# Joining the first layer's output stage with the second layer's head: search of chunk 0 ahead of the units, query weights loaded during the recurrence

## The chip, the cores and the metric

One core of one Trainium2 chip runs the kernel, in one launch, in f32 with a few f16 and integer tables. The metric is the device time of the launch in microseconds (us).

## What is computed

Two layers on 2048 tokens of 128 features (2 sequences of 1024). In each, a layer norm feeds a mixer and a feed-forward part in parallel. Only the end of layer 0's mixer and the start of its feed-forward part matter here:

```python
# end of the mixer: both directions, y is the recurrence's gated output
fh = rmsnorm(y_fwd @ outproj_fwd.T + xn, normf)
bh = rmsnorm(y_bwd @ outproj_bwd.T + flip(xn), normf)
attn = fh + flip(bh)
# feed-forward: product-key memory, 8 heads, 32 x 32 keys, 8 picked
xb  = batchnorm(xn) * gamma + beta
sim = einsum(xb @ w_q.T, keys)            # 2 x 8 x 32 scores a token
s, i = top_k(sim, 8); scores, pk = top_k(all pairs, 8); idx = picked numbers
o = gelu(xn . key_in[idx]) * softmax(scores)
x1 = x + attn + sum(o * key_out[idx])     # then layer 1 on x1
```

## The kernel before, in words

The program is four parts, one after the other, each a block of its own with one instruction list for each engine. Between blocks every engine waits for all others, and the queue of SP (the engine that issues the DMAs) waits for its own last DMAs.

`mamba_prepare` normalizes x, transposes it to `xnT` (features by tokens) and computes what the recurrence reads. A **unit** is one sequence in one direction, so there are four (u = 0 to 3; b = u // 2 is the sequence, d = u % 2 the direction). Line 138 loads x into `t["x"]`, where it stays until the output stage; lines 139 to 146 load the weights, among them `outw` and `normf` for that stage.

`mamba_core` is the recurrence: 128 steps k of 1024 tokens, 32 to a unit; four steps make a group g, so a unit has 8 groups. For each step PE transposes products into PSUM, ACT makes the decay, DVE scans (L587), POOL multiplies by the readout `cb` (L625), PE sums up (L531), and DVE multiplies the result by the gate in `zs` (L594). SP loads the readouts by L464 and the residual's input for the next unit by L470, in the order of its list.

`mamba_out`, lines 628 to 716, is the output stage. PE makes for each unit eight PSUM tiles of 128 tokens, each the sum of `xnT` and two products with `outw` (L665, L668), for the backward direction from a reversed copy `yb` (L677, ACT). ACT sums the squares (L685) and takes the root (L689). DVE makes the reciprocal (L706), scales a forward unit in one instruction (L708) and a backward one in eight that add (L711), then multiplies by `normf` (L714) and adds to x (L716). SP stores each sequence's x1 in DRAM (L653), and the block ends when both stores have landed (L654).

`memory_and_second_layer` does the memory and layer 1 in 4 chunks of 512 tokens. SP loads `wq` and `keysT` (L877), the expert tables `kinT` and `ko` (L879) and layer 1's weights (L881), then x1 of chunk 0 (L886). The **head** is what runs before the loop over chunks:

- PE folds `wq` and `keysT` into `weff` (16 products, L1558) once both are loaded. `wq` and `keysT` lie in the memory that `rone` takes later.
- DVE takes the batch norm's statistics of `xnT` (L1374 to L1389), ACT applies them to chunk 0 (`normed(0)`, L948, gives `xb`), and PE makes the scores of four token groups (`similar(0, g)`, L1428).
- DVE searches: `find(0, g)` takes the best 8 and their places for 16 rows of each group (L1075, L1082), then come the cells, their best (L1118, L1127) and `choose` (L1133 to L1136).
- PE and ACT make `dense(0, 0, CC)` (L1435, L954), eight products with `kinT` and their Gelu. ACT's list has the Sigmoid of `a_col` (L1030) and this ahead of the Sqrt of `coef` (L1033) and the softmax's Exp (L966, `exponentials(0)`).
- DVE: `select` (L1159 to L1180), `indices` (L1186 to L1193), `columns` and `rows` (L1202; rows writes `rone`), `weighted` (L1222 to L1230), with `turn(0)` on PE in between. Then it searches chunk 1 (`find(1, g)` and its cells), and chunk 0's loop begins, whose scatter (L1459) reads `cw` and `rone`.

Each list is written out by hand, so an instruction that waits holds up everything behind it on its engine. The head's order on DVE before the change is:

```python
for g in range(TG):
    find(0, g)
numbers(0, link)
...
choose(0, link, after)
dve.wait_ge(a_ok, 1)
...
select(0, first)
indices(0, first)
columns(0, first)
rows(0, PAIRS * P)
weighted(0, first)
```

Of the kernel before, what the change touches and what calls it, by code (L numbers as in the profile page):

```python
# [7 lines left out]
F32 = mybir.dt.float32  # L8
BF16 = mybir.dt.bfloat16
F16 = mybir.dt.float16  # L10
# [5 lines left out]
P = 128  # L16
# [28 lines left out]
def mamba_prepare(nc, io, t, m):  # L45
# [4 lines left out]
    with ExitStack() as ctx:  # L50
# [19 lines left out]
        dtb = sb("dtb", [P, DIRS, HV])  # L70
        xc = sb("xc", [P, 2, HV, L])
# [25 lines left out]
        N_W = 13  # L97
# [37 lines left out]
        with nc.Block() as block:  # L135
            @block.sync
            def _(sp):
                sp.dma_start(t["x"][:], io["x"].rearrange("(n p) d -> p n d", p=P)).then_inc(x_in, 16)
                for dst, src in ((inw, "inprojT"), (norm, "norm"), (convw, "convw"), (convb, "convb"),
                                 (xpw, "xprojT"), (dtw, "dtwT"), (dtb, "dtb"), (m["Au"], "Alog"), (m["Du"], "Dp"),  # L140
                                 (m["outw"], "outprojT")):
                    sp.dma_start(dst[:], io[src]).then_inc(w_in, 16)
                sp.dma_start(m["normf"][:], io["normf"].to_broadcast([P, D])).then_inc(w_in, 16)
# [117 lines left out]
            def _(dve):  # L261
# [12 lines left out]
                for n in range(NB):  # L274
                    last = nc.vector.bn_stats(stats[:, n], t["x"][:, n])
# [7 lines left out]
                for n in range(NB):  # L283
                    nc.vector.tensor_scalar(xn[:, n], t["x"][:, n], mv[:, n, 0:1], rstd[:, n:n + 1],
                                            ALU.subtract, ALU.mult).then_inc(xn_ok, 1)
# [124 lines left out]
def mamba_core(nc, io, t, m):  # L410

    with ExitStack() as ctx:
# [16 lines left out]

        dtr_in = [sem(f"dtr_in{q}") for q in range(QE)]  # L430
# [20 lines left out]
        with nc.Block() as block:  # L451
            @block.sync
            def _(sp):
# [174 lines left out]
def mamba_out(nc, io, t, m):  # L628

    with ExitStack() as ctx:  # L630
        def sb(name, shape, dt=F32):
            return ctx.enter_context(nc.sbuf_tensor(name, shape, dt))

        def sem(name):
            return ctx.enter_context(nc.semaphore(name))

        v = sb("v", [P, B, LB, D])
        sq_junk = sb("sq_junk2", [P, D])
        yb = sb("yb", [P, B, HV, L])
        ms = sb("ms", [P, UNITS, LB])  # L640
        reg = [ctx.enter_context(nc.psum_tensor(f"out_ps{i}", [P, LB, D], F32)) for i in range(UNITS)]
        o_ok, yb_ok, ssq_ok, ms_ok, sd_ok, step_ok, x1_ok = (
            sem(n) for n in ("o_ok", "yb_ok", "ssq_ok2", "ms_ok2", "sd_ok2", "out_step", "x1_ok"))

        x1_out = sem("x1_out")

        with nc.Block() as block:
            @block.sync
            def _(sp):
                for b in range(B):  # L650
                    sp.wait_ge(x1_ok, b + 1)
                    dst = io["scr_x1"].rearrange("(n p) d -> p n d", p=P)[:, b * LB:(b + 1) * LB, :]
                    sp.dma_start(dst, t["x"][:, b * LB:(b + 1) * LB]).then_inc(x1_out, 16)  # L653
                sp.wait_ge(x1_out, 16 * B)  # L654

            @block.tensor
            def _(pe):
                for u in range(UNITS):
                    b, d = u // DIRS, u % DIRS
                    if d == 1:  # L660
                        pe.wait_ge(yb_ok, HV * (b + 1))
                    for n in range(LB):

                        c0 = b * L + n * P
                        nc.tensor.matmul(reg[u][:, n, :], t["xnT"][:, c0:c0 + P], t["ident"][:], start=True, stop=False)  # L665
                        for h in range(HV):
                            y = m["zs"][:, u, h, :] if d == 0 else yb[:, b, h, :]
                            last = nc.tensor.matmul(reg[u][:, n, :], y[:, n * P:(n + 1) * P], m["outw"][:, d, h, :],  # L668
                                                    start=False, stop=(h == HV - 1))
                    last.then_inc(o_ok, 1)  # L670

            @block.scalar
            def _(act):
                def turn(b):

                    for h in range(HV):
                        nc.scalar.activation(yb[:, b, h, :], m["zs"][:, DIRS * b + 1, h, ::-1], ACT.Copy).then_inc(yb_ok, 1)  # L677

                turn(0)
                for u in range(UNITS):  # L680
                    act.wait_ge(o_ok, u + 1)
                    for n in range(LB):
                        if u or n:
                            act.wait_ge(ssq_ok, LB * u + n)
                        nc.scalar.activation(sq_junk[:], reg[u][:, n, :], ACT.Square, accum_out=ms[:, u, n:n + 1]).then_inc(ssq_ok, 1)  # L685
                    if u == 0:
                        turn(1)
                    act.wait_ge(ms_ok, u + 1)
                    nc.scalar.activation(ms[:, u], ms[:, u], ACT.Sqrt).then_inc(sd_ok, 1)  # L689

            @block.vector
            def _(dve):
                count = [0]

                def chain(ins):

                    ins.then_inc(step_ok, 1)
                    count[0] += 1
                    dve.wait_ge(step_ok, count[0])

                for u in range(UNITS):
                    b, d = u // DIRS, u % DIRS
                    dve.wait_ge(ssq_ok, LB * (u + 1))
                    nc.vector.tensor_scalar(ms[:, u], ms[:, u], 1.0 / D, EPS, ALU.mult, ALU.add).then_inc(ms_ok, 1)
                    dve.wait_ge(sd_ok, u + 1)
                    chain(nc.vector.reciprocal(ms[:, u], ms[:, u]))  # L706
                    if d == 0:
                        chain(nc.vector.tensor_tensor(v[:, b], reg[u][:], ms[:, u, :, None].to_broadcast([P, LB, D]), ALU.mult))  # L708
                        continue
                    for n in range(LB):  # L710
                        last = nc.vector.scalar_tensor_tensor(out=v[:, b, n], in0=reg[u][:, n, :], scalar=ms[:, u, n:n + 1], in1=v[:, b, n],  # L711
                                                              op0=ALU.mult, op1=ALU.add)
                    chain(last)
                    chain(nc.vector.tensor_tensor(v[:, b], v[:, b], m["normf"][:, None, :].to_broadcast([P, LB, D]), ALU.mult))  # L714
                    x = t["x"][:, b * LB:(b + 1) * LB]
                    nc.vector.tensor_tensor(x, x, v[:, b], ALU.add).then_inc(x1_ok, 1)  # L716

# [36 lines left out]
def memory_and_second_layer(nc, io, t, m):  # L754
# [5 lines left out]
    with ExitStack() as ctx:  # L760
# [26 lines left out]
        rone = sb("rone", [P, PAIRS * P, RR], F16)  # L787
# [12 lines left out]
        wide = rone[:].rearrange("p t r -> p (t r)").bitcast(F32)  # L800
        wq = wide[:, 0:16 * D].rearrange("p (a d) -> p a d", a=16)
        keysT = wide[:, 16 * D:16 * (D + NK)].rearrange("p (a k) -> p a k", a=16)

# [45 lines left out]
        ybank = [yps[:], sim[1][:].rearrange("p (n d) -> p n d", d=D)]  # L849
        GI, GA, GB = 3, 2, 4  # L850

        k_in, e_in, w_in, p_in, out_ok = sem("k_in"), sem("e_in"), sem("l1_w_in"), sem("p_in"), sem("l1_out_ok")
# [20 lines left out]
        with nc.Block() as block:  # L873
            @block.sync
            def _(sp):
                for dst, src in ((wq, "wq"), (keysT, "keysT")):
                    sp.dma_start(dst, io[src]).then_inc(k_in, 16)  # L877
# [10 lines left out]

                load(0)
# [54 lines left out]
            def _(act):  # L944
# [77 lines left out]

                act.wait_ge(bn_ok, 1)
                nc.scalar.activation(bsc[:, 0:1], bsc[:, 0:1], ACT.Sqrt).then_inc(bsd_ok, 1)
                act.wait_ge(weff_mm, 1)
                nc.scalar.activation(weff[:], sim[0][:], ACT.Copy).then_inc(weff_ok, 1)
# [16 lines left out]
            def _(dve):  # L1043
# [169 lines left out]
                def rows(first, last):  # L1213

                    for t0 in range(first, last, RPIECE):
                        one_hot(rone[:], RR, rb, t0, t0 + RPIECE)
# [155 lines left out]

                for k in range(T // CH):
# [16 lines left out]
                dve.wait_ge(e_in, 16 * 2)  # L1390
                nc.vector.tensor_scalar(ko[:], ko[:], 1.0 / WSCALE, None, ALU.mult).then_inc(ko_ok, 1)
# [12 lines left out]

                dve.wait_ge(a_ok, 1)
# [281 lines left out]
```

## Time and profile before

| | |
|---|---|
| median of 3 runs | 1087.49 us (1087.26 to 1087.87) |
| the profiled execution | 1088.3 us |
| its span, first to last instruction | 1086.5 us |
| busy in the span | PE 855.2, DVE 824.1, ACT 625.6, POOL 533.9 us |
| TensorE's granted clock, mean | 0.898 |

The profiled execution took 1.8 us more than its span, and 0.8 us more than the median of the runs. In the rows below, times are us from the start of the span unless they are marked ns; PE is TensorE's matmuls, PEld its weight loads, DVE VectorE, ACT ScalarE, POOL GpSimd, SPq the queue of SP. The granted clock is a share of 2.4 GHz, so 0.50 is 1.2 GHz. An f32 matmul stands in two records.

### The profile page before, as it was taken

How to read it: one execution, taken by the hardware profiler on the slowest of the kernel's cores; microseconds unless marked ns; L12 is line 12 of the kernel's file. 1: busy time of each engine (PE TensorE's matmuls, PEld its weight loads, DVE VectorE, ACT ScalarE, POOL GpSimd, SP SyncE). 2: the span in 40 equal slices, each digit the busy share in tenths (PEclk: the TensorE clock that was granted, in tenths of full speed). 3: DMA queues.
4: the chain of work that ended last, by engine and by line, in shares of the span. 5: the costliest groups of instructions: out<-in, count | busy, mean ns of one | idle time of the engine just before them, and what ended most of it. 6: DMA issues, size and time to landing. Idle time of an engine off the chain costs nothing.

```text
span 1086.5 us, 14053 instructions
## 1 busy us (share of the span) xinstructions
PE 855.2 (79%) x4736; PEld 500.2 (46%) x4736; DVE 824.1 (76%) x2200; ACT 625.6 (58%) x1118; POOL 533.9 (49%) x314
## 2 busy tenths in 40 slices
PE   2777738889888889877432179997999889997998
PEld 2223324444444444437310064656645654675565
DVE  5566548999999999974489969998798979932021
ACT  4366779999999999945120026442464146522452
POOL 0022207999998998970000242584084526561332
PEclk9888858999999999999565579999899999997799
DMA  3124224244153251200700000000000000000000
GB/s 86 41 95 142 80 81 113 59 113 121 49 126 97 59 136 39 60 0 21 290 1 0 1 2 1 1 1 23 1 0 1 22 2 0 1 22 2 0 1 11
DMA packets 22002, 51.55 MB, mean 47 GB/s; under 512 B 3903, under 2 KB 10978, under 8 KB 21546
## 3 DMA queue, kind: packets, MB, share of 16 engines
q1 hardware_dynamic: 21929, 50.66, 15.8%
q8 instruction: 37, 0.61, 0.2%
q14 instruction: 36, 0.29, 0.1%
HBM read 39.90 MB, written 10.75 MB: 47 GB/s over the span
## 4 chain that ended last, share of the span: by engine, by line
PE 27%; DVE 19%; ACT 2%; POOL 2%; issue 1%; DMA 0%; SPq 0%; DVEq 0%; ACTq 0%
PE hps L1477 5%; DVE rone L1202 4%; PE sps L1477 4%; DVE i L1082 4%; PE yps L1468 3%; PE sim L1496 2%; PE yps L1496 2%; DVE s L1075 2%; POOL hid L914 2%; PE sps L1435 2%; PE sps L1459 1%; DVE sm L1143 1%; ACT ev L962 1%; PE yps L1494 1%; PE sim L1494 1%
## 5 line engine op out<-in xcount | busy, mean ns | idle before, releaser
L625 POOL TENSOR_TENSOR hc<-hst,cb 128x1024 f32<-128x1024 f32 x128 | 300.0, 2372 | 50.9 <-DVE hst L587 49.8
L587 DVE TENSOR_TENSOR_SCAN hst<-dA,dbx 128x1024 f32<-128x1024 f32 x128 | 286.0, 2271 | 8.0 <-ACT dA L569 5.3
L914 POOL TENSOR_TENSOR hid<-hid,h 128x512 f32<-128x512 f32 x88 | 139.9, 1601 | 198.1 <-ACT h L984 197.9
L558 ACT ACTIVATE prod<-uT,BT 128x256 f32<-128x256 f32 x442 | 188.4, 494 | 3.3 <-PE dbx L507 2.9
L507 PEld LDWEIGHTS dbx<-ident,prod 128*128 128x128 f32 x1024 | 112.6, 143 | 147.8 <-DVE hst L587 90.6
L507 PE MATMUL dbx<-ident,prod 128*128 128x128 f32 x1024 | 142.3, 283 | 41.1 <-DVE hst L587 27.0
L569 ACT ACTIVATE dA<-dtr,Au 128x1024 f32<-128x1024 f32 x128 | 145.4, 1137 | 1.2 <-DVE hst L587 1.0
L531 PE MATMUL yps<-hc,red 128*64 128x512 f32 x512 | 139.1, 623 | 3.4 <-POOL hc L625 3.4
L1202 DVE TENSOR_TENSOR rone<-ecell,iota_r 128x2048 f16<-128x2048 f16 x64 | 104.0, 1698 | 0.0
L1477 PE MATMUL hps<-x2T,w 128*128 128x512 f32 x176 | 87.0, 618 | 1.0 <-ACT h L984 0.9
L1477 PE MATMUL sps<-x2T,w 128*128 128x512 f32 x176 | 84.3, 601 | 0.7 <-ACT h L984 0.7
L933 POOL TENSOR_TENSOR cw<-cw,wp 128x1024 f16<-128x1024 f16 x16 | 30.3, 1921 | 86.1 <-DVE cw L1230 86.1
L190 POOL TENSOR_TENSOR u_t<-dt_t,xc 128x1024 f32<-128x1024 f32 x6 | 16.7, 2799 | 112.4 <-DVE dt_t L347 112.4
L962 ACT ACTIVATE ev<-sps 128x256 f32<-128x256 f32 x64 | 24.5, 383 | 81.6 <-PE sps L1459 79.8
L922 POOL TENSOR_TENSOR gg<-sm,gg 128x256 f32<-128x256 f32 x64 | 45.6, 729 | 48.5 <-DVE sm L1143 48.4
L1459 PE MATMUL sps<-cw,rone 128*128 128x32 f16 x1024 | 41.4, 200 | 27.9 <-DVE sm L1143 27.8
L983 ACT ACTIVATE hid<-sps 128x512 f32<-128x512 f32 x44 | 26.3, 597 | 62.1 <-PE sps L1477 53.0
L1477 PEld LDWEIGHTS hps<-x2T,w 128*128 128x128 f32 x176 | 33.6, 196 | 44.7 <-issue 31.3
L1477 PEld LDWEIGHTS sps<-x2T,w 128*128 128x128 f32 x176 | 33.5, 194 | 44.0 <-issue 30.7
L983 ACT ACTIVATE hid<-hps 128x512 f32<-128x512 f32 x44 | 26.3, 598 | 46.4 <-PE hps L1477 36.3
L1459 PEld LDWEIGHTS sps<-cw,rone 128*128 128x128 f16 x1024 | 36.3, 103 | 34.3 <-DVE sm L1143 31.9
L1496 PE MATMUL yps<-w,hid 128*128 128x128 f32 x320 | 44.2, 285 | 0.0
(241 smaller groups left out, 1418.4 us busy)
## 6 DMA issues: line engine op xcount, KB each, us to landing
cb<-scr_c SPq DMA_DIRECT2D x64, 256.0 KB, 4.0
dtr<-scr_dt SPq DMA_DIRECT2D x32, 256.0 KB, 5.5
scr_xc<-xc SPq DMA_DIRECT2D x8, 512.0 KB, 3.6
scr_dt<-dt_t SPq DMA_DIRECT2D x8, 512.0 KB, 4.6
xch<-scr_xc SPq DMA_DIRECT2D x8, 512.0 KB, 4.6
w<-w_dram SPq DMA_DIRECT2D x1, 2816.0 KB
w<-w_dram SPq DMA_DIRECT2D x1, 1408.0 KB
scr_x<-x SPq DMA_DIRECT2D x2, 512.0 KB, 3.2
```

What stands on the lines that cost most here:

```text
L507: last = nc.tensor.transpose(dbx[k % 2][:, n * P:(n + 1) * P], prod[:, g % NP, n, q].rearrange("t i e -> t (i e)"), t["ident"][:])
L531: last = nc.tensor.matmul(yps[q // 2][E64 * j:E64 * j + E64, cols], m["red"][:], hc[:, (k + j) % NHC, cols], start=False, stop=(p == NPAIR ...
L558: ins = nc.scalar.activation(out, u_, ACT.Copy, scale=b_)
L569: nc.scalar.activation(dA[:, k % NA], m["dtr"][:, q], ACT.Exp, scale=m["Au"][:, u, QE * p + q:QE * p + q + 1]).then_inc(dA_ok, 1)
L587: nc.vector.tensor_tensor_scan(hst[:, k % NH], dA[:, k % NA], dbx[k % 2][:], 0.0, ALU.mult, ALU.add).then_inc(scan_ok, 1)
L625: nc.gpsimd.tensor_tensor(hc[:, k % NHC], hst[:, k % NH], cb[:, g % NC_], ALU.mult).then_inc(hc_ok, 1)
L914: nc.gpsimd.tensor_tensor(h, h, h3[:, i % 2], ALU.mult).then_inc(hid_ok, 1)
L983: nc.scalar.activation(hid[:, i % TILES], hbank[i % 2][0], ACT.Silu)
L1202: return nc.vector.tensor_tensor(out, idx[:, t0:t1, None, :].to_broadcast([P, t1 - t0, half, 2]), iota_r[:, 0:cols].rearrange("p (c x) -> ...
L1459: last = nc.tensor.matmul(sps[k % 2][:, :, :, :, s].rearrange("r w b c -> r (w b c)"), rone[:, tok], cw[:, tok].rearrange("p w c -> p (w c ...
L1477: ins = nc.tensor.matmul(hbank[i % 2][w], w13[:, w, p, k * P:(k + 1) * P], x2T[:], start=True, stop=True)
L1496: last = nc.tensor.matmul(ybank[q][:, g], hid[:, k, blk], w2[:, p, k], start=False, stop=(k == tile0 + FULL - 1))
```

## The change

`mamba_out` goes. Its work becomes part of `memory_and_second_layer`'s block:

- One buffer `wide` of 64 KB a partition lives through all parts. It holds `zs`, `uT`, then `wq`, `keysT`, `outw` and `normf` over `uT` of units 0 and 1, `yb` over that of unit 2, x over that of unit 3, and at last `rone`, now an f16 view of it.
- `wq`, `keysT`, `outw` and `normf` are loaded by SP in the recurrence, ahead of group 17 (second group of unit 2). `mamba_prepare` loads x into a buffer of its own, and the new block loads x again.
- PE's list: `weff` (in `yps`), `similar(0, 0..2)`, unit 0, `similar(0, 3)`, units 1 to 3, `turn(0)`, `dense(0)`, `similar(1, g)`. Units take turns on two pairs of PSUM banks, so unit u from 2 on waits for `v_ok`, the scaling of unit u - 2.
- ACT's list: reversed copy, batch norm's root, `weff`, `xb`, squares of units 0 and 1, reversed copy, Exp of the softmax, roots of units 0 and 1, squares and roots of units 2 and 3, `weights(0)`, Sigmoid, `normed(1)`, `dense(0)`, root of `coef`.
- DVE's list: statistics, search of chunk 0 up to `choose`, units 0 and 1, `select`, units 2 and 3, `indices`, `columns`, a wait until x1 is stored, `rows`, `weighted`, then the scaling of `ko` and the two small operations for `coef`, then the search of chunk 1.

The diff's core:

```diff
 mamba_prepare, @block.sync
-                sp.dma_start(t["x"][:], io["x"].rearrange("(n p) d -> p n d", p=P)).then_inc(x_in, 16)
+                sp.dma_start(x0[:], io["x"].rearrange("(n p) d -> p n d", p=P)).then_inc(x_in, 16)
...
-                                 (m["outw"], "outprojT")):
...
-                sp.dma_start(m["normf"][:], io["normf"].to_broadcast([P, D])).then_inc(w_in, 16)
 mamba_core, @block.sync
                 for g in range(GALL):
                     u, p = g // NPAIR, g % NPAIR
+                    if g == 2 * NPAIR + 1:
+                        sp.wait_ge(dbx_ok, 2 * KU)
+                        for name, src in (("wq", io["wq"]), ("keysT", io["keysT"]), ("outw", io["outprojT"]),
+                                          ("normf", io["normf"].to_broadcast([P, D]))):
+                            sp.dma_start(m[name], src).then_inc(k_in, 16)
...
+                sp.wait_ge(k_in, 16 * 4)
-def mamba_out(nc, io, t, m):
...
 memory_and_second_layer
-        rone = sb("rone", [P, PAIRS * P, RR], F16)
+        rone = m["wide"][:].bitcast(F16).rearrange("p (t r) -> p t r", r=RR)
+        v = hid[:, 0:4].rearrange("p a c -> p (a c)").rearrange("p (b n d) -> p b n d", b=B, n=LB)
+        obank = [[sim[0][:], sim[1][:]], flat]
 @block.sync
-                for dst, src in ((wq, "wq"), (keysT, "keysT")):
-                    sp.dma_start(dst, io[src]).then_inc(k_in, 16)
+                sp.dma_start(m["x"], io["x"].rearrange("(n p) d -> p n d", p=P)).then_inc(x_in, 16)
...
+                for b in range(B):
+                    sp.wait_ge(x1_ok, b + 1)
+                    sp.dma_start(io["scr_x1"].rearrange("(n p) d -> p n d", p=P)[:, b * LB:(b + 1) * LB, :],
+                                 m["x"][:, b * LB:(b + 1) * LB]).then_inc(x1_out, 16)
+                sp.wait_ge(x1_out, 16 * B)
                 load(0)
 @block.scalar
+                backward(0)
                 act.wait_ge(bn_ok, 1)
...
                 normed(0)
+                squares(0)
+                squares(1)
+                backward(1)
+                exponentials(0)
+                deviation(0)
+                deviation(1)
+                squares(2)
+                squares(3)
+                deviation(2)
+                deviation(3)
+                weights(0)
                 act.wait_ge(w_in, W_ALL)
                 nc.scalar.activation(a_col[:], a_col[:], ACT.Sigmoid).then_inc(a_ok, 1)
+                act.wait_ge(sim_ok, TG)
+                normed(1)
                 dense(0, 0, CC)
...
-                exponentials(0)
-                weights(0)
-                act.wait_ge(sim_ok, TG)
-                normed(1)
 @block.vector
+                def scaled(u):
+                    b, d = u // DIRS, u % DIRS
+                    dve.wait_ge(sdm_ok, u + 1)
+                    chain(nc.vector.reciprocal(ms[:, u], ms[:, u]))
+                    if d == 0:
+                        for k in range(2):
...
+                        last.then_inc(v_ok, 1)
+                        return
...
-                dve.wait_ge(e_in, 16 * 2)
-                nc.vector.tensor_scalar(ko[:], ko[:], 1.0 / WSCALE, None, ALU.mult).then_inc(ko_ok, 1)
                 dve.wait_ge(const_ok, 3)
...
                 choose(0, link, after)
+                means(0)
+                means(1)
+                scaled(0)
+                scaled(1)
+                select(0, first)
+                means(2)
+                means(3)
+                scaled(2)
+                scaled(3)
+                indices(0, first)
+                columns(0, first)
+                dve.wait_ge(x1_out, 16 * B)
+                rows(0, PAIRS * P)
+                weighted(0, first)
+                dve.wait_ge(e_in, 16 * 2)
+                nc.vector.tensor_scalar(ko[:], ko[:], 1.0 / WSCALE, None, ALU.mult).then_inc(ko_ok, 1)
                 dve.wait_ge(a_ok, 1)
...
-                select(0, first)
-                indices(0, first)
-                columns(0, first)
-                rows(0, PAIRS * P)
-                weighted(0, first)
 @block.tensor
-                pe.wait_ge(k_in, 16 * 2)
...
+                for g in range(TG - 1):
+                    similar(0, g)
+                unit(0)
+                similar(0, TG - 1)
+                unit(1)
+                unit(2)
+                unit(3)
+                turn(0)
+                pe.wait_ge(e_in, 16 * 2)
+                pe.wait_ge(v_ok, UNITS)
+                pe.wait_ge(ei_ok, 1)
+                pe.wait_ge(hi_ok, 2)
+                dense(0, 0, CC)
+                pe.wait_ge(g_ok, CC)
                 for g in range(TG):
+                    similar(1, g)
```

## Rows read from the trace of the kernel before

**Rows 1.** Busy us of engines by stage: length, PE, PEld, DVE, ACT, POOL, granted clock, DMA.
```profile
486.81:521.27 34.46, 21.68 (x192) 21.52 (x192) 13.07 (x31) 17.68 (x73) 0.00 (x0) 0.88 0.11 31
521.27:537.56 16.29, 9.19 (x35) 8.05 (x36) 4.43 (x17) 2.78 (x4) 0.38 (x3) 0.50 0.94 365
537.56:566.70 29.14, 14.13 (x22) 4.96 (x21) 28.79 (x312) 6.87 (x11) 0.00 (x0) 0.66 0.13 49
566.70:607.72 41.02, 5.72 (x10) 2.48 (x10) 37.09 (x45) 4.30 (x7) 0.00 (x0) 0.56 0.00 0
```

**Rows 2.** Chain of waits, 521 to 704: start us, us, what.
```profile
521.72 5.13 DMA rone<-keysT_dram
...
526.89 7.05 PE sim L1558 x32
...
535.41 2.06 PE trps L1428 x2
...
542.13 0.05 DVE mark L1066
...
569.36 0.43 DVE zr L1159
...
578.19 2.83 DVE wp L1180
...
582.27 0.43 DVE cw L1186
...
586.48 18.16 DVE rone L1202 x16
...
607.77 0.07 DVE mark L1066
...
675.96 27.81 DVE rone L1202 x16
```

**Rows 3.** Timeline of the output stage, DVE and ACT: start us, us, instruction.
```profile
485.59 1.22 DVE L594 TENSOR_TENSOR zs<-yps,zs 128x1024 f32<-128x1024 f32 x1 [4.81 <-PE yps L531]
...
487.33 2.00 ACT L677 ACTIVATE yb<-zs 128x1024 f32<-128x1024 f32 x2 [13.68 <-PEq L451]
...
499.84 1.22 DVE L708 TENSOR_TENSOR v<-out_ps,ms 128x1024 f32<-128x1024 f32 x1
```

**Rows 4.** Waits of SP's queue, 318 to 345 and 500 to 530: total, times, longest.
```profile
SPq L470 <- PE yps L518: 13.5, 1, 13.5
...
SPq L647 <- DMA scr_x<-x: 2.8, 1, 2.8
```

**Rows 5.** Timeline, start of the kernel and head, DVE and ACT.
```profile
16.58 0.87 DVE L289 TENSOR_SCALAR inw<-inw,norm 128x512 f32<-128x512 f32 x2
...
524.36 0.20 ACT L1024 ACTIVATE bsc<-bsc 128x1 f32<-128x1 f32 x1 [11.61 <-DVE bsc L1377]
...
525.36 0.16 DVE L1389 TENSOR_TENSOR bsc<-beta,bsc 128x1 f32<-128x1 f32 x1
...
529.54 0.69 DVE L1391 TENSOR_SCALAR ko<-ko 128x1024 f32<-128x1024 f32 x1 [4.02 <-DMA ko<-ko_dram]
...
567.61 1.28 ACT L966 ACT_TABLE_LOAD   x1
568.91 0.42 ACT L966 ACTIVATE sc<-sc 128x256 f32<-128x256 f32 x1
```

**Rows 6.** Costliest groups of the page, those of `rows`.
```profile
L1202 DVE TENSOR_TENSOR rone<-ecell,iota_r 128x2048 f16<-128x2048 f16 x64 | 104.0, 1698 | 0.0
```

**Rows 7.** Stretches with granted clock (last columns: clock, DMA share, GB/s).
```profile
486.00:488.00 2.00, 0.65 (x6) 0.68 (x7) 0.81 (x1) 0.67 (x1) 0.00 (x0) 1.00 0.00 0
...
530.00:533.95 3.95, 3.93 (x19) 3.79 (x18) 0.23 (x1) 0.00 (x0) 0.00 (x0) 0.50 1.04 430
555.67:560.90 5.23, 5.23 (x6) 2.16 (x7) 5.12 (x44) 1.19 (x2) 0.00 (x0) 0.50 0.00 0
560.90:563.00 2.10, 2.10 (x6) 1.02 (x5) 2.10 (x29) 1.29 (x3) 0.00 (x0) 0.96 0.01 4
```

More of the change, by code:

```diff
@@ L274, in _ @@
                 for n in range(NB):
-                    last = nc.vector.bn_stats(stats[:, n], t["x"][:, n])
+                    last = nc.vector.bn_stats(stats[:, n], x0[:, n])
                 after(step(last))
@@ L625, in _ @@
                     nc.gpsimd.tensor_tensor(hc[:, k % NHC], hst[:, k % NH], cb[:, g % NC_], ALU.mult).then_inc(hc_ok, 1)
-def mamba_out(nc, io, t, m):
[L630 to L716, printed above, removed]
@@ L1021, in chunk, with backward, squares, deviation @@
                     act.wait_ge(hid_ok, HT * (j + 1))
+                def backward(b):
+                    if b:
+                        act.wait_ge(o_ok, DIRS * b)
+                    for h in range(HV):
+                        nc.scalar.activation(m["yb"][:, h, :], m["zs"][:, DIRS * b + 1, h, ::-1], ACT.Copy).then_inc(yb_ok, 1)
+                def squares(u):
+                    act.wait_ge(o_ok, u + 1)
+                    for n in range(LB):
+                        if u or n:
+                            act.wait_ge(ssq_ok, LB * u + n)
+                        nc.scalar.activation(sq_junk, mixed_out(u, n), ACT.Square, accum_out=ms[:, u, n:n + 1]).then_inc(ssq_ok, 1)
+                def deviation(u):
+                    act.wait_ge(ms_ok, u + 1)
+                    nc.scalar.activation(ms[:, u], ms[:, u], ACT.Sqrt).then_inc(sdm_ok, 1)
+                backward(0)
                 act.wait_ge(bn_ok, 1)
@@ L1215, in rows @@
                     for t0 in range(first, last, RPIECE):
-                        one_hot(rone[:], RR, rb, t0, t0 + RPIECE)
+                        one_hot(rone, RR, rb, t0, t0 + RPIECE)
                 def weighted(n, made):
@@ L1371, in chunk, with means @@
                     assert made2[0] == LINKS, made2
+                def means(u):
+                    dve.wait_ge(ssq_ok, LB * (u + 1))
+                    nc.vector.tensor_scalar(ms[:, u], ms[:, u], 1.0 / D, EPS, ALU.mult, ALU.add).then_inc(ms_ok, 1)
+                def scaled(u):
[4 more added lines that the diff above has]
+                        for k in range(2):
+                            out = v[:, b, HB * k:HB * k + HB]
+                            last = nc.vector.tensor_tensor(out, obank[u % 2][k].rearrange("p (n d) -> p n d", d=D),
+                                                           ms[:, u, HB * k:HB * k + HB, None].to_broadcast([P, HB, D]), ALU.mult)
+                        last.then_inc(v_ok, 1)
+                        return
+                    dve.wait_ge(v_ok, u)
+                    for n in range(LB):
+                        last = nc.vector.scalar_tensor_tensor(out=v[:, b, n], in0=mixed_out(u, n), scalar=ms[:, u, n:n + 1], in1=v[:, b, n],
+                                                              op0=ALU.mult, op1=ALU.add)
+                    last.then_inc(v_ok, 1)
+                    dve.wait_ge(v_ok, u + 1)
+                    chain(nc.vector.tensor_tensor(v[:, b], v[:, b], m["normf"][:, None, :].to_broadcast([P, LB, D]), ALU.mult))
+                    if b == 0:
+                        dve.wait_ge(x_in, 16)
+                    x = m["x"][:, b * LB:(b + 1) * LB]
+                    nc.vector.tensor_tensor(x, x, v[:, b], ALU.add).then_inc(x1_ok, 1)
                 for k in range(T // CH):
@@ L1554, in chunk, with unit @@
                     last.then_inc(at_mm, 1)
-                pe.wait_ge(k_in, 16 * 2)
+                def unit(u):
+                    b, d = u // DIRS, u % DIRS
+                    if d == 1:
+                        pe.wait_ge(yb_ok, HV * (b + 1))
+                    if u >= 2:
+                        pe.wait_ge(v_ok, u - 1)
+                    for n in range(LB):
+                        c0 = b * L + n * P
+                        nc.tensor.matmul(mixed_out(u, n), t["xnT"][:, c0:c0 + P], t["ident"][:], start=True, stop=False)
+                        for h in range(HV):
+                            y = m["zs"][:, u, h, :] if d == 0 else m["yb"][:, h, :]
+                            last = nc.tensor.matmul(mixed_out(u, n), y[:, n * P:(n + 1) * P], m["outw"][:, d, h, :],
+                                                    start=False, stop=(h == HV - 1))
+                    last.then_inc(o_ok, 1)
+                bank = yps[:].rearrange("p n d -> p (n d)")
                 for a in range(16):
-                    last = nc.tensor.matmul(sim[0][:, a * NK:(a + 1) * NK], wq[:, a], keysT[:, a], start=True, stop=True)
+                    last = nc.tensor.matmul(bank[:, a * NK:(a + 1) * NK], m["wq"][:, a], m["keysT"][:, a], start=True, stop=True)
                 last.then_inc(weff_mm, 1)
                 pe.wait_ge(weff_ok, 1)
+                for g in range(TG - 1):
[12 more added lines that the diff above has]
+                pe.wait_ge(g_ok, CC)
                 for g in range(TG):
-                    similar(0, g)
-                pe.wait_ge(e_in, 16 * 2)
-                pe.wait_ge(top_ok, TG)
-                dense(0, 0, CC)
+                    similar(1, g)
                 pe.wait_ge(w_in, W_ALL)
                 pe.wait_ge(ko_ok, 1)
-                turn(0)
-                pe.wait_ge(ei_ok, 1)
-                pe.wait_ge(hi_ok, 2)
-                for g in range(TG):
-                    similar(1, g)
                 for j in range(STEPS):
@@ L1621, in program, with part @@
         m["gamma"], m["beta"] = sb("gamma", [D, 1]), sb("beta", [D, 1])
+        m["wide"] = wide = sb("wide", [P, PAIRS * P * RR // 2])
+        def part(first, shape, names):
+            size = int(np.prod(shape))
+            axes = dict(zip(names.split(), shape))
+            flat = wide[:, first:first + size]
+            return flat if len(shape) == 1 else flat.rearrange(f"p ({names}) -> p {names}", **axes)
+        m["zs"] = part(0, (UNITS, HV, L), "u h l")
+        m["uT"] = part(8192, (UNITS, LB, E), "u n e")
+        m["wq"] = part(8192, (16, D), "a d")
+        m["keysT"] = part(10240, (16, NK), "a k")
+        m["outw"] = part(10752, (DIRS, HV, D), "s h d")
+        m["normf"] = part(11264, (D,), "d")
+        m["yb"] = part(12288, (HV, L), "h l")
+        m["x"] = part(14336, (NB, D), "n d")
         with ExitStack() as mctx:
@@ L1624, in mb @@
                 return mctx.enter_context(nc.sbuf_tensor(name, shape, dt))
-            m["outw"] = mb("outw", [P, DIRS, HV, D])
-            m["normf"] = mb("normf", [P, D])
-            t["x"] = mb("x", [P, NB, D])
             m["Au"] = mb("Au", [P, UNITS, NPAIR * QE])
```

26 lines of the change are left out of this document (15 added, 11 removed).

## The prediction

> **What bounds the kernel now.** I looked first at the busy time of each engine by stage [rows 1]. From the recurrence's end to the search (486.81 to 537.56) DVE is busy 13.07 us of 34.46 and then 4.43 of 16.29. From there it is busy all but 0.35 us of the search, and 37.09 of 41.02 us up to the search of chunk 1. Then I read the chain of waits [rows 2]. It runs through the load of `keysT`, `weff` on PE and the first scores to DVE at 537.56, and from there it is DVE's list, with short crossings to ACT and PE, up to the search of chunk 1 at 607.77. So the stretch that this change reorders is 120.96 us, from the last gate product (L594, which ends at 486.81 [rows 3]) to 607.77. What follows is the same code and starts from that search, so I count the gain there and let the rest shift with it.
>
> **Loads in the recurrence: nothing.** Ahead of group 17 SP issues `wq`, `keysT`, `outw` and `normf`, 1.6 MB. The wait on `dbx_ok` holds up only SP's list behind it: the residual's input and the readout of group 19, for which PE and POOL wait. In that stretch SP sat 13.5 us waiting for the residual products [rows 4]. At the 430 GB/s of the head's loads [rows 7] the four take about 3.7 us and fit inside. If that cover were gone, the readouts would come up to 3.7 us late. A gain is excluded, as this stretch only gets more to do.
>
> **Two loads fewer at the start: nothing.** DVE scales the first weights at 16.58 with no wait ahead of it [rows 5], so they had landed. The second load of x (1 MB, about 2.4 us at the same rate) has until DVE's first addition to x, some 40 us later.
>
> **From the last gate product to the search: 9.2 us in place of 50.75.** The stage's drain, the block boundary and the 5.13 us load on the chain go; the units move behind the search. What is left is three engines' short lists. ACT: as now, it starts at 487.33, with the reversed copy of 2.00 [rows 3]; then a table load of 1.28 [rows 5] and the batch norm's root, at 490.6. DVE's statistics need 3.1 us (from the old block's start at 521.27 to the root at 524.36 [rows 1, 5]) and are ready just ahead of that. From the root to the shift's end took 1.16 us (524.36 to 525.52 [rows 5]): 491.8. `xb` 0.84 and the first scores, half of the 2.06 us that they took at 1.2 GHz [rows 2], give a search at 493.9: 7.1 us, the lower end. It asks that `weff` runs at 2.4 GHz and ends by 490.9. At 1.2 GHz `weff` takes its 7.05 us again, to 494.4, and 3.6 us of `weff` copy, `xb` and scores (533.95 to 537.56 [rows 2]) follow: 498.0, or 11.2 us. The granted clock is 1.00 where this block starts, but it stayed at 0.50 all through these same products before [rows 7]. The nearest rows thus disagree, and I take 9.2, half way.
>
> **Search and choose: 29.14 us, unchanged** [rows 1]. `similar(0, 3)` now has unit 0 ahead of it on PE. A unit is 21.68 / 4 = 5.42 us of PE [rows 1]. A group's search takes some 4.5 us (537.56 to 542.13 [rows 1, 2]), so the fourth starts 13.5 us after the first, and its scores are there.
>
> **Softmax's Exp and two roots: 2.05 us**, where 2.66 us lay between `choose` and `select` (566.70 to 569.36 [rows 1, 2]). The units' scaling waits for their roots, these for the Exp, and that for `choose`. Exp 0.42, table load 1.28, root 0.20 [rows 5], and 0.15 for handing over. The Exp's own table load is off this path, since ACT has nothing to do ahead of it. Behind the Exp stand ACT's other roots and `weights(0)`; DVE waits for these later.
>
> **The units on DVE: 14.0 us**, no longer beside idle time but on DVE's path. They are 13.07 us [rows 1]; two halves in place of one forward scaling, gaps between dependent instructions and a root to wait for make 14.0. Does DVE wait for PE? Unit 2 starts when DVE has scaled unit 0, about 1.5 us into its units (1.22 [rows 3] and the reciprocal). From then DVE has 5.5 us of units and 11.65 of `select` before it asks for the squares of units 2 and 3: 17.1 us. PE needs 10.84 us for both at 2.4 GHz and ACT 3.1 for the last squares (its 17.68 us less two reversed copies and a table load, by four [rows 1, 3, 5]): 13.9. PE comes to this idle, so at 1.2 GHz. If the first 5.2 us run at 1.2 GHz, as those of `dense` did [rows 7], that costs 2.6 us: 16.5, still no wait. If all of it does, PE takes 21.7, and DVE waits 7.7 us. The nearest row is `dense`, which follows the same idling: I take 0.
>
> **`select` 11.65 us** (569.36 to 581.01), **`indices` and `columns` 4.2** (582.27 to 586.48), **`rows` and `weighted` 21.3** (586.48 to 607.77), unchanged [rows 2]. The 1.26 us in which DVE waited for `turn(0)` go: PE does it during units 2 and 3.
>
> **The wait until x1 is stored: 0.** The second store is issued when `indices` begins; before, SP waited 2.8 us for it [rows 4], and DVE has 4.2 us of other work. Behind this wait stand everything in DVE's list and so POOL's weighting and PE's scatter. I give it 0 to 2 us.
>
> **`ko` and `coef`: 1.0 us.** The 0.69 us of `ko` [rows 5] lay in idle time and the two one-column operations (0.16 each [rows 5]) beside the Exp's table load; now they stand ahead of the search of chunk 1.
>
> **`dense(0)` and `similar(1, g)`: nothing.** They are now behind units 2 and 3. PE was busy 14.13 us in the whole stage that held `dense` and the scores [rows 1]; with `weights(0)` and two table loads on ACT ahead some 19 us. DVE has 4.2 + 21.3 + 1.0 = 26.5 us meanwhile.
>
> **Sum.** 9.2 + 29.14 + 2.05 + 14.0 + 11.65 + 4.2 + 21.3 + 1.0 = 92.5 us in place of 120.96: 28.4 us less. The profiled execution's 1088.3 becomes 1059.9; the median of the runs is 0.8 lower, so 1059.1.
>
> **A rule that speaks against it.** The change puts a table switch between Exp and root on DVE's path. The row shows a load of 1.28 us and the Exp 0.02 us behind it [rows 5]. The Trainium skill, page "ScalarE: Activation LUTs", section "What ACT_TABLE_LOAD costs", adds a drain of about 1.38 us to every switch; by that the result would be about 1060.5, an estimate from that page. No row here shows the drain.
>
> **Rivals.**
>
> *PE stays at 1.2 GHz through the head.* For it: the clock was 0.50 through all of 521.27 to 537.56 [rows 1], `weff` included. Against it: the output stage's clock was 0.88 on average, and `dense` got it back [rows 1, 7]. Price: 2.0 for `weff`. Three scores of 2.06 and unit 0 at half speed are 17.0 us, so the fourth search is 3.5 late. Unit 1, its squares, the second reversed copy and a table load then end 34.3 us after the search's start, against 29.14 + 3.5: 1.7. Units 2 and 3 cost 7.7. In all 14.9: 1074.0. Chance 0.11.
>
> *The switch costs a further wait.* If ACT is held about as long again as the load's 1.28 us at the Exp-to-root switch, nothing on DVE can run in its place: 1060.4. The 0.02 us gap speaks against it. Chance 0.04. The skill's page above would be its reason.
>
> *`rone` as an f16 view of an f32 buffer loses DVE's speed.* That is the one that ends slower. The chain of waits holds 16 of these instructions in the head, 18.16 us, and 16 in chunk 0, 27.81 [rows 2]: 46 us. At twice the time each, 46 us come on top: 1105. It decides from 1.6 times on (28.4 / 46). Against it: the source `ecell` of the same instructions [rows 6] is already such a view. Chance 0.03.
>
> *The search doesn't come early*, because something in the new lists stands ahead of it that I missed, and the gain is eaten up by it: 1087.5. I find nothing: of the units only the first reversed copy is ahead, on ACT, and the weights have landed long before. Chance 0.02.
>
> **Numbers.** My forecast has 0.80. The lower end of the first term takes 2.1 us off, and 1 us for gaps that I put too high makes 1056. The range reaches up to 1068, for the upper end of the first term, 2 us for the store and half of the units' possible wait; beyond it lie the slow-clock case and the slower ones, 0.16 with some of the forecast's own tail below. A difference of 0.2% (2.2 us) is about what a measurement of this kernel can tell from none. Faster: 0.80 + 0.11 + 0.04 = 0.95; same 0.02; slower 0.03.
>
> **What would show it.** After the change the first MAX8 of the search stands 7 to 11 us behind the last gate product; DVE idles some 2 us between `choose` and the first reciprocal, and under 1 us ahead of those of units 2 and 3; `rows` follows `columns` without a wait; chunk 1's search starts near 579.3. The recurrence ends at 486.8 as before. I am wrong if that end moves, if DVE idles over 3 us ahead of unit 2's scaling, if one `rows` instruction of the head takes more than its 1.2 us, or if the part behind 607.77 doesn't merely shift.

## The result and the profile after

The changed kernel takes 1059.36 us (median of 4 runs, 1055.23 to 1060.30), the kernel before, run beside it, 1087.38 (1087.18 to 1087.87): a ratio of 0.9745, interval 0.9718 to 0.9773. The forecast was 1059.1. The profiled execution took 1060.22, with a span of 1058.4.

The stretch that the change reorders goes from the end of the last gate product (now L600) to chunk 1's search. Cut as in the prediction, busy time by stage (length; PE, PEld, DVE, ACT, POOL; granted clock, DMA share, GB/s) answers to [rows 1]:

```profile
486.65:496.27 9.62, 7.59 (x35) 6.49 (x36) 3.74 (x16) 4.79 (x6) 0.38 (x3) 0.62 0.83 257
496.27:525.45 29.18, 14.74 (x102) 12.11 (x101) 28.83 (x312) 9.07 (x35) 0.00 (x0) 0.79 0.36 149
525.45:553.86 28.41, 13.78 (x101) 13.38 (x102) 25.81 (x52) 9.49 (x41) 0.00 (x0) 0.74 0.09 27
553.86:580.01 26.15, 11.53 (x22) 4.49 (x22) 26.08 (x27) 9.16 (x13) 2.42 (x2) 0.76 0.08 23
```

In [rows 1] DVE was busy 17.50 us of the first 50.75. Now it idles for most of 9.62, and behind that it is busy 80.72 of 83.74. The stretch is 93.36 us in place of 120.96. The chain of waits of after shows what the parts are made of:

```profile
487.20 5.45 PE yps L1569 x32
492.68 0.60 ACT weff L973
493.27 0.71 ACT xb L874
...
494.12 2.06 PE trps L1422 x2
496.27 0.15 DVE mark L1022
...
525.52 0.18 ACT sc L892
...
525.96 1.28 ACT L967
527.25 0.22 ACT x2T L967
527.49 0.21 DVE x2T L1338
...
533.84 0.34 DVE zr L1115
...
545.40 0.09 DVE x2T L1332
545.51 0.22 ACT x2T L967
...
552.10 0.35 DVE cw L1142
...
556.22 18.16 DVE wide L1158 x16
...
577.51 0.60 DVE ko L1403
578.11 1.80 DVE coef L1405
579.94 0.15 DVE coef L1406
```

Three things are to be seen. The DMA of [rows 2] is gone, and `weff` on PE stands first. Behind the start of the search, ACT comes in twice: for the Exp with its switch to the root, and at 545.51 for 0.22 us. Everything else there is DVE's list. And `coef`, a product of one column, takes 1.80 us on the chain, where such an operation took 0.16 [rows 5]. The timeline shows what runs beside it, first DVE's instructions, then POOL's (idle time ahead and its releaser in brackets):

```profile
577.43 0.68 DVE L1403 TENSOR_SCALAR ko<-ko 128x1024 f32<-128x1024 f32 x1
578.03 1.87 DVE L1405 TENSOR_TENSOR coef<-a_col 128x1 f32<-128x1 f32 x1
579.94 0.15 DVE L1406 TENSOR_SCALAR coef<-coef 128x1 f32<-128x1 f32 x1
```

```profile
577.60 7.94 POOL L859 TENSOR_TENSOR cw<-cw,wp 128x1024 f16<-128x1024 f16 x4 [90.04 <-DVE cw L1186]
```

POOL begins its four weighting products at 577.60, 0.43 us ahead of `coef`. The first of them lasts 2.29 us, to 579.89, and `coef` ends at 579.90.

What comes behind chunk 1's search merely shifts: by 27.76 us there, by 28.1 at the end of the span.

### The profile page after: what moved, and what is told of

Its sections match the earlier page's. It is cut to its first block, busy times and chain, and to the rows that moved or that the text cites. A ratio compares the mean times of both kernels' runs of the same rounds, so it can differ in the third digit from the quotient of the medians.

```text
span 1058.4 us, 14051 instructions
## 1 busy us (share of the span) xinstructions
PE 851.2 (80%) x4736; PEld 499.3 (47%) x4736; DVE 825.2 (78%) x2202; ACT 628.3 (59%) x1120; POOL 534.6 (51%) x314
## 4 chain that ended last, share of the span: by engine, by line
PE 27%; DVE 21%; POOL 2%; ACT 2%; issue 1%; DVEq 0%; ACTq 0%
PE hps L1471 5%; DVE wide L1158 4%; PE sps L1471 4%; DVE i L1038 4%; PE yps L1462 3%; PE sim L1490 2%; PE yps L1490 2%; DVE s L1031 2%; POOL hid L840 2%; PE sps L1453 1%; DVE sm L1099 1%; PE sps L1429 1%; DVE sc L1074 1%; ACT ev L888 1%; PE yps L1488 1%
## 5 line engine op out<-in xcount | busy, mean ns | idle before, releaser
L564 ACT ACTIVATE prod<-wide,BT 128x256 f32<-128x256 f32 x442 | 188.9, 497 | 3.1 <-PE dbx L513 2.7
L1158 DVE TENSOR_TENSOR wide<-ecell,iota_r 128x2048 f16<-128x2048 f16 x64 | 104.1, 1698 | 0.0
L1453 PE MATMUL sps<-cw,wide 128*128 128x32 f16 x1024 | 41.4, 200 | 28.0 <-DVE sm L1099 27.8
L1453 PEld LDWEIGHTS sps<-cw,wide 128*128 128x128 f16 x1024 | 36.2, 102 | 34.3 <-DVE sm L1099 31.9
```

The costliest lines, as they stand in the source:

```text
L564: ins = nc.scalar.activation(out, u_, ACT.Copy, scale=b_)
L1158: return nc.vector.tensor_tensor(out, idx[:, t0:t1, None, :].to_broadcast([P, t1 - t0, half, 2]), iota_r[:, 0:cols].rearrange("p (c x) -> ...
L1453: last = nc.tensor.matmul(sps[k % 2][:, :, :, :, s].rearrange("r w b c -> r (w b c)"), rone[:, tok], cw[:, tok].rearrange("p w c -> p (w c ...
```

## The experiments

All lengths below are read from one profile each. "The stretch" is from the end of the last gate product to the first record of chunk 1's search, 93.36 in after. Medians stand beside them, but two runs of one kernel differ by up to 5 us, which the first experiment takes up; the kernel before had medians of 1087.34 to 1087.76 in the three series.

**The changed kernel once more.** No edit.

> The changed kernel once more, unaltered, for its spread (four runs gave 1055.23 to 1060.30, where the kernel before stayed within 0.69). Theory: the spread is TensorE's granted clock around the start of the block, so a run nearer 1055 shows in its profile a shorter product of the query weights than 5.45 us, a shorter last reduce, or a mean clock above 0.911, and the vector engine's rows last what they lasted. Rival: the spread is a transfer (the store that the rows wait for), and the clock rows are the same in short and long runs.

Five runs gave 1055.89 to 1059.88, median 1058.28; this profile is of the 1055.89. It is 4.3 us shorter than the first one, and only 0.7 of that lies ahead of chunk 1's search (`coef` ends at 579.40 in place of 580.09). The last reduce is shorter (1.94 us in place of 3.51), but the product of the weights is longer (5.79 in place of 5.45). The rest comes later. In the last chunk, from 941 to 1018 in the first profile, the feed-forward takes 77.11 us, here 74.85. Most of that is one wait of DVE for the 32 products of L1462 on PE, first in after, then in this run:

```profile
964.70 0.69 DVE L1193 TENSOR_TENSOR xc<-xc,yps 128x512 f32<-128x512 f32 x1 [10.15 <-PE yps L1462]
```

```profile
961.02 0.69 DVE L1193 TENSOR_TENSOR xc<-xc,yps 128x512 f32<-128x512 f32 x1 [8.53 <-PE yps L1462]
```

The products took 9.04 us at a granted clock of 0.81, here 7.41 at 1.00. Between 715 and 824, 1.6 us more arise, and there too PE is slower in the first profile: from 757.80 it needs 5.5 us at a clock of 0.62 for eight matmul records of the feed-forward, here 3.4 us at 1.00, although it had been busy without a break for the 13 us before. So the theory held for the clock as the cause and missed the place: between these two runs, most of the difference arises behind the block, and the mean clock of the whole run (0.911 in the long run, 0.909 in the short one) doesn't show it. The kernel before had such runs too (one at 1082.55 beside eight of 1085.69 to 1088.14). That is why I compare stretches, and medians only where they differ by more.

**The load back in the head.**

```diff
-   for name, src in (("wq", io["wq"]), ("keysT", io["keysT"]), ("outw", io["outprojT"]),
+   for name, src in (("outw", io["outprojT"]),
...
+   for name in ("wq", "keysT"):
+       sp.dma_start(m[name], io[name]).then_inc(kq_in, 16)
...
+   pe.wait_ge(kq_in, 16 * 2)
```

SP issues the two at the start of the block; PE's wait stands ahead of `weff`.

> Query weights and keys are loaded at the start of the block, as before the change; all else as after. Theory: the load lies on the path, because the product of the weights is the first thing that the chain to the search needs. It is issued at about 487.2, takes about 5.5 us, the product then starts near 493 at the lower clock (7.05 us in the profile before) and the search starts near 503 in place of 496.27: +7 us, near 1066. Rival: the load is hidden by the statistics of the normalisation (bsc ready at 491.54), and only 2 to 3 us are lost, near 1062.

The median is 1064.14 (1061.27 to 1067.53). The timeline of PE:

```profile
490.14 7.04 PE L1573 MATMUL yps<-wide 128*128 128x32 f32 x32 [7.36 <-DMA wide<-keysT_dram]
```

PE waits 7.36 us for the load, and the product then runs wholly at the lower clock (0.50 in 490 to 497). The search starts 16.77 us after the last gate product in place of 9.62, and the stretch is 100.52: 7.2 longer, as the theory said (4.8 to 5.9 by the medians). The absolute times that it had guessed were 2 to 3 us late, because this execution was 2.6 us ahead already at its first scan. The recurrence itself, from the first scan to the last gate product, takes 323.37 us without the early load of these two (`outw` and `normf` stay early), 323.35 with it and 323.32 in the kernel before: the loads there cost nothing.

**The units first.**

```diff
+                for u in range(UNITS):
+                    unit(u)
...
+                for u in range(UNITS):
+                    means(u)
+                    scaled(u)
```

The first loop stands ahead of `weff` on PE, the second ahead of `find(0, g)` on DVE, and ACT's list is put in the same order.

> The units of work all go ahead of chunk 0's scores and search, on all engines; one block and the early load stay. Theory: the order is worth the wait that it fills and no more. The vector engine waits for TensorE and the scalar engine at the start, the search begins after the fourth unit near 518, and the whole comes out about 8 us longer than after, near 1067. Rival: the order is worth nothing beside the one block and the early load (within 1 us of after).

The median is 1067.18 (1066.11 to 1067.95), near the 1067 expected. The stretch is 105.70: 12.3 longer, more than the total. The search starts 35.1 us after the last gate product, later than I had guessed, because DVE waits three times for the squares; its timeline:

```profile
495.36 0.17 DVE L1332 TENSOR_SCALAR x2T<-x2T 128x8 f32<-128x8 f32 x1 [4.56 <-ACT x2T L962]
...
502.53 0.17 DVE L1332 TENSOR_SCALAR x2T<-x2T 128x8 f32<-128x8 f32 x1 [5.20 <-ACT x2T L962]
...
515.74 0.17 DVE L1332 TENSOR_SCALAR x2T<-x2T 128x8 f32<-128x8 f32 x1 [5.96 <-ACT x2T L962]
```

These waits are 15.7 us. With the search first they lie under it, so the order is worth 12.3 us of the 27.6 in this stretch. By the medians it is 7.8 to 8.9, since part is given back later. The rival, that it is worth nothing beside the one block and the early load, falls.

**No cover.**

```diff
-                select(0, first)
                 means(2)
                 means(3)
                 scaled(2)
                 scaled(3)
+                select(0, first)
```

> Units 2 and 3 of the vector engine stand ahead of the selection instead of behind it; nothing else changes. Theory: the selection is what covers TensorE's units 2 and 3 and the scalar engine's squares, whose last record ends at 545.27 while the vector engine comes to them at 545.32. Without it the vector engine idles near 11.7 us from 533.84, and chunk 1's search starts some 12 us later: near 1071. Rival: TensorE and the scalar engine are done early enough without it, and the order costs 0 to 1.3 us.

The median is 1067.48 (1066.96 to 1068.37). DVE waits for ACT's squares ahead of both means:

```profile
540.14 0.17 DVE L1332 TENSOR_SCALAR x2T<-x2T 128x8 f32<-128x8 f32 x1 [6.20 <-ACT x2T L962]
545.50 0.17 DVE L1332 TENSOR_SCALAR x2T<-x2T 128x8 f32<-128x8 f32 x1 [5.19 <-ACT x2T L962]
```

6.20 and 5.19 make 11.4, a wait of 1.21 for `turn(0)` on PE comes back, and the stretch is 105.87: 12.5 longer, as the theory said. By the medians the total is 8.1 to 9.2 longer. In this run and the one before it 1.6 us are given back between chunk 1's search and 702; the rest of the difference I did not trace. DVE goes on from the last squares at 545.50, in after at 545.32, so `select` is their whole cover, and there is none to spare.

**`ko` and `coef` early.**

```diff
                 means(1)
+                dve.wait_ge(e_in, 16 * 2)
+                nc.vector.tensor_scalar(ko[:], ko[:], 1.0 / WSCALE, None, ALU.mult).then_inc(ko_ok, 1)
                 scaled(0)
...
                 columns(0, first)
+                dve.wait_ge(a_ok, 1)
+                chain(nc.vector.tensor_tensor(coef[:], a_col[:], a_col[:], ALU.mult))
```

> The scaling of ko goes into the vector engine's wait for the exponential, and the two coef operations go ahead of the columns and rows, so that neither stands behind the weighted rows while GpSimd works on them. The stretch counted is from the end of the last gate product to the start of chunk 1's search (93.44 in after). Theory: coef took 1.87 because GpSimd's products began at 577.60; moved away it takes 0.15 as before, and ko's 0.68 is hidden: stretch near 91.2, 2.2 less. Rival: coef's length is its own in this place (a first read of a freshly loaded column), so it stays near 1.8 wherever it stands and only ko is won: 0.6 less.

**The square with one tensor input**, left where it was.

```diff
-   chain(nc.vector.tensor_tensor(coef[:], a_col[:], a_col[:], ALU.mult))
+   chain(nc.vector.tensor_scalar(coef[:], a_col[:], a_col[:, 0:1], None, ALU.mult))
```

> The square of a_col is made in the same place by the form with one tensor operand and a column as scalar, in place of a product of two tensors. Theory (an operation with two tensor inputs waits while GpSimd holds its instruction): the row falls from 1.87 to about 0.15, the stretch to about 91.7. The Trainium skill, SBUF — State Buffer, section Who interferes with whom, states the rule for two tensor inputs. Rival: any vector operation that starts there waits for GpSimd, whatever its inputs, and the row stays at 1.8.

The row of `coef` in the timeline of DVE, first in the one, then in the other:

```profile
556.23 0.15 DVE L1402 TENSOR_TENSOR coef<-a_col 128x1 f32<-128x1 f32 x1
```

```profile
578.02 0.21 DVE L1405 TENSOR_SCALAR coef<-a_col 128x1 f32<-128x1 f32 x1
```

In the second kernel POOL begins at 577.58 as in after, and DVE's operation at 578.02, in the same place. Moved, the product of two tensors takes 0.15; in place, the form with one tensor takes 0.21. Both rivals fall: it is neither the length of `coef` itself nor POOL against any operation, but POOL against this form. POOL pays as well: its first product takes 2.29 us in after and 2.30 in the second kernel, where `ko` runs beside it, and 1.92 in the first, where `ko` has been moved away. The stretches are 90.92 and 91.69, 2.4 and 1.7 less than in after, as expected; the medians 1054.19 (1051.49 to 1057.14) and 1055.99 (1052.55 to 1058.54). The Trainium skill, page "SBUF — State Buffer", has in the section on who interferes with whom the rule that would do this: a DVE operation with two inputs in SBUF and a GpSimd operation that reads SBUF lock each other out for a whole instruction. Row and rule agree.

**Idle products in the tail**, three ahead of the last reduce and one behind it.

```diff
+   pe.wait_ge(scan_ok, KALL - 1)
+   for _ in range(3):
+       nc.tensor.matmul(dbx[0][:, 0:CH], t["ident"][:], t["xnT"][:, 0:CH], start=True, stop=True)
...
+   nc.tensor.matmul(dbx[0][:, 0:CH], t["ident"][:], t["xnT"][:, 0:CH], start=True, stop=True)
```

> Three idle products of 512 columns ahead of the recurrence's last reduce and one behind it, written to a buffer that nobody reads; nothing is left out. Theory: the last reduce (3.51 with its rows at the lower clock in after) and the product of the query weights (5.45, between 3.5 and 7.05) are long because the granted clock has fallen to 0.69 in 483 to 487 and 0.74 in 487 to 491. With TensorE at work the reduce loses up to 1.6, and the search starts 7.5 to 8.5 after the last gate product in place of 9.6, no less because bsc is ready only 4.9 after it. Total 1.5 to 3 less. Rival: the clock falls all the same, and the stretch and the tail stay within 0.5.

The median is 1055.16 (1053.94 to 1057.54). The last two gate products lie 4.64 us apart, 6.19 in after, but the clock fell in 487 to 489 to 0.75, the product of the weights took 5.69, the search began 9.87 after the last gate product, and the stretch was 93.65. So the theory held for the tail and failed behind it. **`ko` and `coef` early together with the idle products** kept the clock up until the product of the weights was done:

> The edits of ko and coef put early and of the idle products together, as a version that could beat both kernels. Theory: the gains add, 2.2 and 1.5 to 3: some 4 to 5 less than after, near 1054 where after had a median of 1058 to 1059 with a spread of 5. Rival: only the part of coef and ko stays, 2.2 less.

1051.38 (1049.88 to 1052.60), ratio 0.9676 (0.9654 to 0.9698); the product of the weights 3.73, the search 8.03 after the last gate product, the stretch 89.62. Did the clock differ by the program or by the execution? Both were run again:

> The kernel of e6_warm_tail once more. In its first profile the idle products shortened the recurrence's tail (last two gate products 4.64 apart, 6.19 in after), but the clock of 487 to 489 was 0.75 and the product of the query weights took 5.69; in e7_both, with the same idle products, the clock there was 1.00 and it took 3.73. Theory: the idle products decide the tail alone, and what the clock does behind them varies between executions: the tail is again near 4.64, the product of the query weights anywhere from 3.5 to 7. Rival: e6's clock belongs to this program, and the product is again 5.5 to 5.9 with the search 9.9 after the last gate product.

> The kernel of e7_both once more, beside e6_again and e8_fill_exp_wait. Theory (the clock varies between executions): tail near 4.64, the stretch from the last gate product to chunk 1's search between 89.6 and 92. Rival (the clock belongs to the program): product of the query weights 3.73 again, the search 8.0 after the last gate product, stretch 89.6. Either way the median stays 4 to 9 under that of after.

Medians 1054.84 (1053.41 to 1059.72) and 1051.24 (1049.77 to 1053.17; ratio 0.9663, 0.9647 to 0.9679). The product of the weights in PE's timeline, idle products alone in the first run, then in the second:

```profile
486.57 5.69 PE L1573 MATMUL yps<-wide 128*128 128x32 f32 x32 [0.77 <-PEq L451]
```

```profile
485.98 3.92 PE L1573 MATMUL yps<-wide 128*128 128x32 f32 x32 [0.77 <-PEq L451]
```

So the clock varies between executions of one program. Of five profiles with idle products, four have 3.73 to 3.96 and a search 8.03 to 8.15 after the last gate product. All five profiles without them that have this order and the early load (after, its repeat, no cover, the two of `coef`) have 9.47 to 9.97. The tail is 4.64 in all five with idle products, and without them 6.10 to 6.19 in five of seven and 4.61 in two. So the idle products win about 1.5 us twice, mostly, and not for certain. The medians fit that: with `ko` and `coef` early, 1051.38 and 1051.24 with idle products, 1054.19 without.

**The remaining wait filled.** As the two edits together, with two of `select`'s comparisons put into the wait for the Exp and the roots:

```diff
                 nc.vector.tensor_scalar(ko[:], ko[:], 1.0 / WSCALE, None, ALU.mult).then_inc(ko_ok, 1)
+                equal(0)
+                equal(1)
                 scaled(0)
                 scaled(1)
-                select(0, first)
+                select(0, first, 2)
```

> As e7_both, with the first two of the selection's four comparisons (0.75 each) put ahead of the first reciprocal, where the vector engine still waits 1.25 for the exponential, the table load and the roots. Theory: the wait is filled, but the vector engine now comes to the means of units 2 and 3 some 1.25 earlier, and those squares have no time to spare (it waited 0.16 to 0.33 for them in e4 and e7): the wait is moved there, and the stretch changes by less than 0.4. Rival: the squares are done in time, and the stretch is 1.25 shorter than in e7_again.

```profile
541.87 0.17 DVE L1339 TENSOR_SCALAR x2T<-x2T 128x8 f32<-128x8 f32 x1 [1.08 <-ACT x2T L966]
```

The wait ahead of the first reciprocal is gone, and 1.08 us of waiting for the squares of unit 3 takes its place. The stretch is 89.10, 0.47 under the 89.57 of the last run of both edits; I had said under 0.4. The median, 1052.64 (1052.08 to 1053.23), is no better. From here on the squares of units 2 and 3 are the bound, PE and ACT ahead of them, not DVE.

## Why the forecast was right, and where it missed

Term by term, forecast and measured (each from the chain of after):

| part | forecast | measured |
|---|---|---|
| last gate product to search | 9.2 | 9.62 (486.65 to 496.27) |
| search and choose | 29.14 | 29.18 (to 525.45) |
| Exp, switch, root | 2.05 | 2.04 (to 527.49) |
| units on DVE | 14.0 | 13.05 (6.35 to 533.84, 6.70 from 545.40) |
| `select` | 11.65 | 11.56 (533.84 to 545.40) |
| `indices`, `columns` | 4.2 | 4.12 (to 556.22) |
| `rows`, `weighted` | 21.3 | 21.29 (to 577.51) |
| `ko`, `coef` | 1.0 | 2.50 (to 580.01) |
| sum | 92.5 | 93.36 |

*The step that failed* is "`ko` and `coef`: 1.0 us": it counted the operations at their lengths of [rows 5] and forgot what the move put them beside. `coef` now starts while POOL weights the rows that DVE has just finished, and this product of two tensors is held up for 1.7 us. The two experiments on `coef` show it. The other mis-sized term is the units, 0.95 too high: my allowance for gaps and a root was not needed, as the units take 13.05 with their gaps and a wait of 0.20 us for the second root. With the 0.42 of the first term, these misses leave 0.86 in the sum. That the median was met this closely is partly luck, all the more as single runs move by some us.

*The first term* was taken half way between a `weff` at either clock, and that is what happened: 5.45 us between 3.5 and 7.05, with a granted clock of 0.98 in 487 to 489 and 0.50 in 489 to 491. The two experiments around it measured both ends: 7.04 with the load in the head, 3.73 with PE kept at work. Half way thus stood for a clock that fell during the product, which the prediction had no row for. Its lower end of 7.1 us was not reached even with the short product: the search then stood 8.03 behind, because the clock fell to 0.50 behind the product and the first scores took 2.04 us, not half of 2.06.

*No wait ahead of units 2 and 3* came out, but barely: the last square ends at 545.27 and DVE comes at 545.32, waits 0.20 us for the root, and without `select` waits 11.4. The forecast's own margin was 17.1 against 16.5. Measured from DVE's scaling of unit 0, it was 16.3 against 16.2: PE took 13.0 for the two units and ACT 3.2 for the last squares.

*The switch*: the load of 1.28 follows the Exp at 525.96, the root the load at 527.25, and DVE waited 1.85 us. Neither a further wait of 1.28 nor the drain of 1.38 that the prediction names shows, so this rival fell.

*The store of x1*: DVE enters `rows` without a wait (its 16 instructions follow `columns` at 556.22). SP's wait for the store ended at 555.48, 0.7 us earlier. Zero was right. *`rone` as a view* took 18.16 us for 16, the same as [rows 2], and the search started early. These rivals fell, as did PE at the lower clock through the head: it was at 0.50 from 490 to 497, but at 0.99 from 499 to 505, where unit 0 ran, and at 0.79 over the whole search.

*Loads in the recurrence: nothing* was right, by the 323.3 us that it takes in all three cases. The cover was there: SP's wait for the residual products fell from 13.5 us to 11.3.

## What to carry to other kernels

Where one engine's list is the chain, put its longest independent work first and let the others' slower work run under it; then ask how much cover is left, since with none to spare the next gain only becomes another wait. When an instruction is moved, price it beside its new neighbours and not only by its old length: one column took 1.87 us because it came to stand beside a product of POOL that DVE itself had just released. And a median met closely says little while terms can cancel; compare the sum term by term.

## What the runs showed of the hardware

A one-column DVE product of two SBUF tensors, 0.15 us long, took 1.87 us while a POOL instruction of 2.29 us ran, and ended with it; the same square with one tensor and a column as scalar took 0.21 in that place. That POOL instruction took 1.92 where no scaling of `ko` on DVE ran beside it. PE's clock, at one program, was granted differently from run to run: the same 16 products took 5.69 and 3.92 us in two profiles, the same 32 products of the last chunk 9.04 us at 0.81 and 7.41 at 1.00. With four idle products of 512 columns the recurrence's tail was 4.64 us in all five profiles, where five of seven without them had 6.10 to 6.19, and in four of the five the clock stayed up through the next product.
